# Axial attention on eight cores: the values product of 64-token lines spread over eight array tiles, its halves in two PSUM banks

### Which function is being tuned?

```
for l in (0, 1):  split x (4,128,128,32) into ll and three high bands (2x2 Haar)      # L0
ll  = ll + 0.25 * axial_attention(ll)                  # 32x32 tokens
for l in (1, 0):  hp = hp + gain * axial_attention(mix(hp));  x = inverse Haar(ll, hp)
#   axial_attention: for axis in (columns, rows):
#       X = layernorm(x); Q, K, V = X @ wq+bq, X @ wk+bk, X @ wv+bv        (4 heads of 32)
#       x = concat_heads(softmax(Q K^T / sqrt(32)) V) @ wp + bp
out = trend + irfft(einsum(rfft(x - trend)[:64], W))   # trend: moving average of 25      # L1
```

### What does the change do?

A fine unit's values product now puts the four lines on four column groups and the two key halves on the two row halves: eight different 64x32 tiles. The key halves go to two banks, `ps_pair`, whose banks are also `ps_u` and `ps_q`. `ps_u` takes the transposed tokens too, `ps_q` the queries. The copy to `u_t` reads both banks for fine units. New waits keep users of the shared banks apart. Fine and coarse units now have one layout of output weights. PE issues the transposed tokens ahead of the outputs; ScalarE copies the attended values and makes the deviations ahead of the exponentials; VectorE makes the variances ahead of the scaling of heads. Two of the late mode products are issued in step 48, into the score banks.

```diff
-        ps_q = pb("ps_q", [PART, 512])
-        ps_u = pb("ps_u", [PART, 512])
+        ps_pair = pb("ps_pair", [PART, 2, 512])
+        ps_u, ps_q = ps_pair[:, 0], ps_pair[:, 1]
...
 # VectorE, unit_step
+                if pair_at(n, SCALE) is not None:
+                    variances(pair_at(n, SCALE))
                 if segment_of(n - 3):
                     scale_heads(n - 3)
-                if pair_at(n, SCALE) is not None:
-                    variances(pair_at(n, SCALE))
...
 # ScalarE, copy_tokens, copy_attended, unit_step
-                nc.scalar.activation(z_t[:, p % 2], ps_q[:, 0:2 * PART], ACT.Identity, bias=1.0).then_inc(s_ztc, 1)
+                nc.scalar.activation(z_t[:, p % 2], ps_u[:, 0:2 * PART], ACT.Identity, bias=1.0).then_inc(s_ztc, 1)
...
+                if seg.fine:
+                    copy(u_t[:, u % 2].rearrange("p (h part q) -> p h part q", h=HEADS, part=2),
+                         ps_pair[:, :, 0:2 * PART].rearrange("p part (h q) -> p h part q", h=HEADS)).then_inc(s_uc, 1)
...
                     copy_transposed(n - 1)
-                if segment_of(n):
-                    exponentials(n)
                 if segment_of(n - 2):
                     copy_attended(n - 2)
                 if pair_at(n, SCALE) is not None:
                     deviations(pair_at(n, SCALE))
+                if segment_of(n):
+                    exponentials(n)
...
 # TensorE, transposed_tokens
-                before = min(first_unit(p) - TOKENS + 2, STEPS)
+                before = first_unit(p) - TOKENS - 2
                 if before > 0:
-                    pe.wait_ge(s_qc, before)
+                    pe.wait_ge(s_uc, before)
...
 # TensorE, queries
+                if u >= 4:
+                    pe.wait_ge(s_uc, u - 3)
...
 # TensorE, attended
+                pe.wait_ge(s_ztc, sum(first_unit(k) <= u + 2 + TOKENS for k in range(PAIRS)))
+                pe.wait_ge(s_qc, min(u + 4, STEPS))
...
-                        row, col = (HALF * (s % 2), 2 * k + s // 2) if g.fine else (0, CHUNK * k + s)
...
-                            keys, chans = slice(g.length * part, g.length * (part + 1)), slice(row + CH * part, row + CH * (part + 1))
-                            last = mm(ps_u[chans, g.asked * col:g.asked * (col + 1)], values[keys, p % VALUES, CHUNK * cp + s],
-                                      prob_t[keys, u % 2, asked], start=True, stop=True)
+                            keys = slice(g.length * part, g.length * (part + 1))
+                            if g.fine:
+                                to = ps_pair[CH * s:CH * (s + 1), part, 0:2 * PART].rearrange("p (h k q) -> p k h q", h=HEADS, k=g.chunks)[:, k]
+                            else:
+                                col = CHUNK * k + s
+                                to = ps_u[CH * part:CH * (part + 1), g.asked * col:g.asked * (col + 1)]
+                            last = mm(to, values[keys, p % VALUES, CHUNK * cp + s], prob_t[keys, u % 2, asked], start=True, stop=True)
...
 # TensorE, unit_step
+                if pair_at(n, TOKENS) is not None:
+                    transposed_tokens(pair_at(n, TOKENS))
                 if segment_of(n - 3):
                     outputs(n - 3)
-                if pair_at(n, TOKENS) is not None:
-                    transposed_tokens(pair_at(n, TOKENS))
...
-                if n == STEPS - 1:
-
-                    pe.wait_ge(s_qc, STEPS)
+                if n == STEPS:
+
+                    pe.wait_ge(s_sub, 2 * STEPS)
                     mode_dft_product(HEAD_GROUPS)
+                    mode_dft_product(HEAD_GROUPS + 1)
                 if n == STEPS + 1:
-
-                    pe.wait_ge(s_sub, 2 * STEPS)
-                    mode_dft_product(HEAD_GROUPS + 1)
                     mode_dft_product(HEAD_GROUPS + 2)
```

More of the change, by code:

```diff
@@ L228, in half_image @@
         w_score = sb("w_score", [PART, 2, HEADS, PART])
-        w_out_fine = sb("w_out_fine", [PART, HEADS, HEAD_OUT])
-        w_out_coarse = sb("w_out_coarse", [PART, 2, HEADS, HEAD_OUT])
+        w_out = sb("w_out", [PART, 2, HEADS, HEAD_OUT])
         low_weights = sb("low_weights", [PART, 2 * HEADS * CH])
@@ L290, in half_image @@
         ps_score = pb("ps_score", [PART, CHUNK, 512])
-        ps_q = pb("ps_q", [PART, 512])
         ps_out = pb("ps_out", [PART, 2, 512])
-        ps_u = pb("ps_u", [PART, 512])
-        low_products = [ps_u[:, 0:PART], ps_u[:, PART:2 * PART]]
-        ps_mode = lambda g: ps_q[:, :] if g == HEAD_GROUPS else ps_score[:, 2 + g % 2]
-        ps_spectral = lambda g: (ps_u[:, :], ps_out[:, 0])[g] if g < HEAD_GROUPS else (ps_q, ps_u)[g % 2][:, :]
+        ps_pair = pb("ps_pair", [PART, 2, 512])
+        ps_u, ps_q = ps_pair[:, 0], ps_pair[:, 1]
+        low_products = [ps_out[:, 0, 0:PART], ps_out[:, 0, PART:2 * PART]]
+        ps_mode = lambda g: ps_score[:, 2 + g % 2]
+        ps_spectral = lambda g: ps_out[:, g] if g < HEAD_GROUPS else (ps_q, ps_u)[g % 2]
         ps_image = [*(ps_score[:, s] for s in range(CHUNK)), ps_out[:, 0]]
@@ L481, in store_pair @@
                 if seg.length == HALF and not seg.rows:
-                    dst = fine[band].rearrange("q (h j w f) c -> h j w q (f c)", h=2, j=4, w=2)
+                    dst = fine[band].rearrange("q (h j f) c -> h j q (f c)", h=2, j=4)
                     for part in range(2):
-                        sp.dma_start(dst[part][j], ring[:, PART * part:PART * (part + 1)]).then_inc(done, 16)
+                        sp.dma_start(dst[part][j], half_rows(ring, part)).then_inc(done, 16)
                 elif seg.length == HALF:
@@ L513, in load_attention @@
                     row = HALF * n + QUARTER * part + 8 * j
-                    src = fine_out[band][j].rearrange("(part g) (w q) c -> part w g (q c)", part=2, w=4)[part]
+                    src = fine_out[band][j].rearrange("s (part cp q) c -> part cp s (q c)", part=2, cp=2)[part]
                     sp.dma_start(att_fine[row:row + 8, m], src).then_inc(s_fload[band], 16)
@@ L558, in _ @@
             nc.gpsimd.memset(w_score[:, :, :, :], 0.0)
-            nc.gpsimd.memset(w_out_fine[:, :, :], 0.0)
-            nc.gpsimd.memset(w_out_coarse[:, :, :, :], 0.0)
+            nc.gpsimd.memset(w_out[:, :, :, :], 0.0)
             nc.gpsimd.memset(ln_eps[:, :], LN_EPS)
@@ L712, in _ @@
             for part in range(UNITS):
-                rows, unit = slice(CH * part, CH * (part + 1)), 2 * (part % 2) + part // 2
-                nc.vector.memset(w_out_coarse[rows, :, :, AUG * part + CH:AUG * (part + 1)], 1.0 / CH)
-                nc.vector.memset(w_out_fine[rows, :, AUG * unit + CH:AUG * (unit + 1)], 1.0 / CH).then_inc(s_ones, 1)
+                rows = slice(CH * part, CH * (part + 1))
+                nc.vector.memset(w_out[rows, :, :, AUG * part + CH:AUG * (part + 1)], 1.0 / CH).then_inc(s_ones, 1)
             def add_trend(g):
@@ L774, in coarse_weights @@
                 rows, cols = slice(CH * part, CH * (part + 1)), slice(AUG * part, AUG * part + CH)
-                unit = 2 * (part % 2) + part // 2
-                nc.vector.tensor_copy(w_out_coarse[rows, HIGH, :, cols], w_out_fine[rows, :, AUG * unit:AUG * unit + CH])
                 nc.vector.tensor_scalar(w_score[rows, LOW, :, rows], by_head(low_weights[rows, 0:PART]), KD ** -0.5, None, ALU.mult)
-                nc.vector.tensor_copy(w_out_coarse[rows, LOW, :, cols], by_head(low_weights[rows, PART:2 * PART])).then_inc(s_wcoarse, 1)
+                nc.vector.tensor_copy(w_out[rows, LOW, :, cols], by_head(low_weights[rows, PART:2 * PART])).then_inc(s_wcoarse, 1)
             def coarse_work(step):
@@ L969, in copy_fine_weights @@
                 for part in range(4):
-                    rows, unit = slice(CH * part, CH * (part + 1)), 2 * (part % 2) + part // 2
+                    rows = slice(CH * part, CH * (part + 1))
                     copy(w_score[rows, HIGH, :, rows], by_head(ps_score[rows, 0, 0:PART]), KD ** -0.5)
-                    last = copy(w_out_fine[rows, :, AUG * unit:AUG * unit + CH], by_head(ps_score[rows, 1, 0:PART]))
+                    last = copy(w_out[rows, HIGH, :, AUG * part:AUG * part + CH], by_head(ps_score[rows, 1, 0:PART]))
                 last.then_inc(s_wcopy, 1)
@@ L1022, in copy_attended @@
                     act.wait_ge(s_out, u - 1)
-                copy(u_t[:, u % 2].rearrange("p (h w q) -> p h w q", h=HEADS, q=seg.queries),
-                     ps_u.rearrange("p (w h q) -> p h w q", h=HEADS, q=seg.queries)).then_inc(s_uc, 1)
+                if seg.fine:
+                    copy(u_t[:, u % 2].rearrange("p (h part q) -> p h part q", h=HEADS, part=2),
+                         ps_pair[:, :, 0:2 * PART].rearrange("p part (h q) -> p h part q", h=HEADS)).then_inc(s_uc, 1)
+                else:
+                    copy(u_t[:, u % 2].rearrange("p (h w q) -> p h w q", h=HEADS, q=seg.queries),
+                         ps_u.rearrange("p (w h q) -> p h w q", h=HEADS, q=seg.queries)).then_inc(s_uc, 1)
```

(14 more changed lines are left out.)

### What did one profiled run look like?

One profiled execution on the slowest core, in us unless ns is written; L12 is line 12 of the kernel. 1 busy time (PEld: TensorE's weight loads), 2 busy tenths in 40 slices (PEclk: granted clock), 3 DMA queues, 4 the chain that ended last, 5 costly groups with the idle time before them and its releaser, 6 DMA issues.

```text
span 297.8 us, 13572 instructions; the slowest of 8 cores (294.9 to 297.8 us)
## 1 busy us (share of the span) xinstructions
PE 269.2 (90%) x5736; PEld 228.6 (77%) x5736; DVE 241.2 (81%) x485; ACT 181.7 (61%) x375; POOL 154.7 (52%) x243
## 2 busy tenths in 40 slices
PE   0798599999979999999999999999799999979984
PEld 0687578787848787998887878898688888867973
DVE  2897988899989977677778788767867899896785
ACT  2934467766755767666566777666667768645312
POOL 6273346465516444664445546877656577416400
PEclk9999999999979999999999999999999999998999
DMA  6970000610000000000011212122213321120113
GB/s 145 235 98 2 4 2 2 135 43 13 17 18 3 21 22 13 12 18 23 20 28 23 35 39 39 37 53 54 44 29 74 47 46 28 35 67 23 36 30 143
DMA packets 38200, 13.09 MB, mean 44 GB/s; under 512 B 32283, under 2 KB 35867, under 8 KB 38140
## 3 DMA queue, kind: packets, MB, share of 16 engines
q1 hardware_dynamic: 38140, 12.22, 19.8%
HBM read 6.71 MB, written 4.19 MB: 37 GB/s over the span
## 4 chain that ended last, share of the span: by engine, by line
PE 86%; DVE 5%; issue 4%; ACT 2%; DMA 2%; SPq 0%; ACTq 0%
PE ps_q L1143 17%; PE ps_u L1209 16%; PE ps_out L1224 15%; PE ps_score L1188 14%; PE ps_score L1172 13%; PE ps_q L1129 3%; PE ps_score L1106 2%; DVE row_sums L844 2%; DMA narrow_in<-in_narrow 2%; DVE spectral L720 1%; PE ps_u L1117 1%; DVE row_max L729 1%; PE ps_q L1117 1%; DVE prob L739 1%; PE ps_score L1283 1%
## 5 line engine op out<-in xcount | busy, mean ns | idle before, releaser
L729 DVE TENSOR_REDUCE row_max<-ps_score 128x16 f32<-128x1024 f32 (+1 forms) x48 | 52.3, 1089 | 28.4 <-PE ps_score L1172 28.2
L929 ACT ACTIVATE prob_t<-ps_score 128x512 f32<-128x512 f32 x84 | 46.5, 595 | 31.7 <-PE ps_score L1188 29.7
L1143 PE MATMUL ps_q<-z_t,w_score 128*128 128x128 f32 x384 | 57.0, 291 | 3.0 <-issue 2.4
L615 POOL TENSOR_TENSOR z<-x_centered,x_rstd 128x256 f32<-128x256 f32 x32 | 19.8, 619 | 69.9 <-ACT x_rstd L1033 69.9
L1209 PE MATMUL ps_u<-prob_t,values 64*32 64x256 f32 (+3 forms) x1280 | 53.3, 300 | 0.0
L1188 PE MATMUL ps_score<-wide_in,prob 128*128 128x128 f32 x336 | 46.3, 278 | 7.5 <-issue 4.0
L1143 PEld LDWEIGHTS ps_q<-z_t,w_score 128*128 128x128 f32 x384 | 47.4, 194 | 6.7 <-issue 3.9
L929 ACT ACTIVATE q_t<-ps_q 128x512 f32<-128x512 f32 x48 | 28.7, 597 | 37.1 <-PE ps_q L1143 37.1
L1172 PEld LDWEIGHTS ps_score<-z_t,q_t 32*64 32x64 f32 x3072 | 38.2, 132 | 15.4 <-issue 14.8
L739 DVE TENSOR_TENSOR prob<-ps_score,row_max 128x512 f32<-128x512 f32 x72 | 46.4, 686 | 1.2
L1188 PEld LDWEIGHTS ps_score<-wide_in,prob 128*128 128x128 f32 x336 | 37.4, 143 | 11.8 <-issue 11.0
(11 more groups left out here) (113 smaller groups left out, 313.8 us busy)
## 6 DMA issues: line engine op xcount, KB each, us to landing
x_rows<-in_x SPq DMA_DIRECT2D x8, 256.0 KB, 6.5
fine<-out_ring SPq DMA_DIRECT2D x24, 64.0 KB
x_in<-fine SPq DMA_DIRECT2D x24, 64.0 KB, 2.8
out<-row_diffs SPq DMA_DIRECT2D x4, 256.0 KB, 2.5
fine_out<-out_ring SPq DMA_DIRECT2D x12, 64.0 KB
x_rows<-fine_out SPq DMA_DIRECT2D x24, 32.0 KB
coarse_rows<-low SPq DMA_DIRECT2D x4, 128.0 KB, 3.4
x_rows<-high SPq DMA_DIRECT2D x2, 256.0 KB, 4.2
```

The lines of the kernel that those rows point to most:

```text
L729: nc.vector.tensor_reduce(most, src, AX.X, ALU.max).then_inc(s_max, 1)
L929: copy = lambda out, src, scale=1.0: nc.scalar.activation(out, src, ACT.Copy, scale=scale)
L1143: last = mm(out, w_score[:, g.weights, head], tokens, start=True, stop=True)
```

### How long did it take before?

| what | value |
|---|---|
| median of 3 runs | 300.6 us (300.04 to 301.32) |
| profiled execution | 299.98 us, span of the slowest core 297.8 us |
| busy: PE, VectorE, ScalarE, GpSimd | 90%, 81%, 61%, 52% |
| chain that ended last, by engine | PE 86%, DVE 5%, issue 4%, ACT 2%, DMA 2% |
| PE ps_u L1209 (values product) in that chain | 16% |
| from scores to scores in the chain: fine columns, units 4 to 10 | 4.99 to 5.17 us |
| the same, coarse columns, from 113.82 us on | 4.21 and 4.51 us in turn |
| the same, fine rows, from 219.81 us on | 5.15 to 5.79 us |

### Did it help?

Run time went up by 2.2%.

The changed kernel took 307.39 us (median of 4 runs, 305.39 to 308.32) against 300.63 us for the kernel before: a ratio of 1.0215, with an interval of 1.0156 to 1.0274. It is slower by some 6.8 us.

The account below looks back on a forecast made before the run. A loop of 4.91 us beside TensorE's queue was taken to bound plain fine steps; fine columns 3, fine rows 1 and tail 0.6 us came off 300.6, giving 296.0 us, between 291.0 and 300.3.

Parts of the forecast that it names:

- the values product takes about half on eight tiles: TensorE, fine units: the product, 1.00 us in a fine step, takes about half, freeing 18 us over 36 units.
- most of the freed time is off the path: Plain fine steps: a second loop beside TensorE's queue, 4.91 us, lets the step fall only from 4.99 to about 4.91.
- 3 us from the fine columns: Fine columns: steps with transposed tokens, 5.1 to 5.2 us, can give 0.2; about 24 x 0.12 = 3 us.
- 1 us from the fine rows: 12 fine row steps of 5.15 to 5.8 us: excess partly VectorE's work and waits for loaded lines; gain 1 us.
- 0.6 us from the tail: Tail, where short products alternate with waits for the copy of attended values: gain about 0.6 us.
- the coarse units gain nothing: Coarse units keep their product: no gain, at worst 0.1 us each lost to queries waiting for copied values.
- A slower time, about 308 us: Token transposes: late z stalls each of some 28 pairs 0.43 us, 12 us in all; chance of slower 0.10.
- 4.6 us off in all: Whole kernel: fine columns, fine rows and tail sum to 3 + 1 + 0.6 = 4.6 us off 300.6.

### Why was the prediction wrong?

The main cause: in the fine rows (units 36 to 47, lines of 64 tokens) TensorE runs out of instructions. Its program comes in packets of 256 instructions, and the change moved the edge of a packet in most of these steps from the queries into the scores, right behind the shortened values product. There TensorE halted for about 1 us a step, and the eight steps from unit 39 to 47 took 49.2 us instead of 42.0 (median of the cores). With nothing changed but 192 instructions put ahead of the changed kernel, whose results nobody reads, it took 297.88 us instead of 307.39; no halt at an edge was left inside the scores on any core, and those eight steps took 40.3 us. With 36 such instructions the kernel before, its old product kept, went from 300.20 to 304.35 us.

How a halt comes about can be read from packets and chain together (core 0 of each kernel, us). The packet holds the instructions behind the edge; the halt lasts from the second column to the third; "moved 36" is the kernel before with the 36 added instructions:

```
kernel             packet sets out   edge reached   TensorE goes on
before                 218.94           221.18          221.49
before                 224.76           227.09          227.62
before, moved 36       225.26           227.11          227.67
before, moved 36       231.33           233.00          233.51
changed                222.63           224.23          225.25
changed                228.63           230.51          231.51
```

From a packet's start to the first instruction behind the edge it was 2.2 to 2.9 us in both kernels. The packet itself took only 0.9 to 1.6 us of it: at every halt of over 0.25 us on these cores TensorE went on 1.2 to 1.6 us after the packet had landed, and often it had landed before the edge was reached. In the fine rows the packet sets out, as a rule, with the values product or within the transposes just ahead of it. In the kernel before, a product of 1.0 us, scores of 0.84 us and some queries lay between it and the edge, 2.2 to 2.4 us in three of four cases, so only 0.1 to 0.5 us was left over. In the changed kernel the product takes about half, and the edge comes before the scores are done: 1.6 to 1.9 us at seven of nine edges on core 0, and 0.6 to 1.0 us of halt. On the slowest core the idle engine cost more than its halt. After one of 2.12 us there the granted clock stood at 0.50, the lower level of 1.2 GHz, and the queries took 2.00 us for 1.09. The chain of that core, and then its windows (us; busy time and count of each engine; granted clock; DMA share; GB/s):

```profile
218.84 0.79 PE ps_score L1177 x41
219.62 2.12 issue
221.74 0.43 PE ps_score L1177 x14
222.17 2.00 PE ps_pair L1148 x8
```

```profile
216.00:219.00 3.00, 2.71 (x66) 2.19 (x72) 2.91 (x8) 2.12 (x5) 1.48 (x4) 1.00 0.39 61
222.20:224.50 2.30, 2.30 (x11) 2.30 (x12) 2.24 (x3) 0.29 (x1) 0.79 (x2) 0.50 0.44 70
227.00:230.00 3.00, 2.71 (x109) 2.40 (x88) 1.85 (x5) 2.73 (x7) 1.85 (x3) 1.00 0.23 76
```

The steps of the prediction, one by one:

- That the values product takes about half on eight tiles: right, roughly. It shows 0.66 us for 1.07. The Trainium skill, "TensorEngine Tiling (Array Packing)", section Tiling Modes, lists eight tiles of 64x32 that work independently; the trace agrees with the shorter product.
- That most of the freed time is off the path, because a loop through the score banks (scores, maximum, transposes, copy, next scores) bounds a plain fine step at 4.91 us: right in kind. The step measured 4.95, and the freed time became a wait of the scores for the copy of the transposed weights: 9.7 us in 33 steps, where it had been 0.2 us, once.
- 3 us from the fine columns: too much. They gave 1.7 us (114.5 to 112.8 over 22 steps, median of the cores): a plain step fell by 0.05 us, and one with transposed tokens by 0.1 (median of these steps 5.08 to 4.98) and not by 0.2.
- 1 us from the fine rows, whose excess was put down to VectorE's work and waits for loaded lines: this step failed, and it set the sign. In place of the gain, the eight steps from unit 39 lost 7.2 us (42.0 to 49.2). The gaps ahead of, among and behind the queries there in the kernel before (1.61, 0.31, 0.53 and 0.12 us on core 0) were the same halts at the edges of packets: they lie 256 instructions apart, and 228 added instructions ahead of the kernel before took 1.9 us off it (300.19 to 298.34 us). The sum counted neither the 46 added semaphore instructions, which moved the edges, nor that a faster stretch leaves a packet less time to arrive.
- 0.6 us from the tail: not seen. From the scores of unit 47 to the end it was 34.9 us before and 35.2 after (median of the cores), and with the edges moved by 228 and 192 instructions 35.1 and 34.9. That the coarse units gain nothing was right: units 16 to 24 took 35.4 us before and 35.5 after.
- A slower time, about 308 us, if the normalised tokens z come too late for their transposes: not the mechanism that struck, and it is chance that its time lies near the measured 307.39. In the step shown z was ready at 65.35 us, and the transposes start at 65.55 us, right behind the queries; on no core do they wait for z.
- 4.6 us off in all: with hardly a halt in either kernel (at most 0.5 us on any core in units 36 to 47) the change was worth 0.46 us on the slowest core, 297.88 us with 192 instructions added against 298.34 for the kernel before with 228, and the intervals of their ratios overlap. In the spans of all cores over all these runs it is 1.2 us (medians 293.2 and 294.4).

The Trainium skill, "Runtime: NRT & Kernel Launch", section Instruction fetch mechanics, states that an engine's instructions are refilled in blocks of 16 KiB, 256 instructions, by the sequencer's own DMA queue, and that the cost of crossing a block's edge is "mostly hidden". The traces agree with the block: packets of 16,384 bytes, and halts 256 instructions apart. With the cost they agree in the fine columns, where on core 0 of either kernel no edge shows a halt; in the fine rows an edge cost up to 2.1 us, and the measurement decides.

Left open: why the packet sets out so late in the fine rows, and what passes between its landing and the next instruction. Load on the DMA engines is not needed for it: on core 0 of the changed kernel TensorE passed edges at 243.75 and 250.00 us, the next packets set out 3.6 and 3.5 us later with the DMA engines 1% and 3% busy in between, and halts of 0.94 and 0.68 us followed. Whether row loads add to it elsewhere was not tried.

### What carries over to other kernels?

A pause that the profile calls "issue" in the midst of products that wait for nothing is to be checked against the count of instructions: here pauses 256 apart were the program's own arrival, and no dependency of the kernel. A change that adds waits or shortens a dense stretch of TensorE moves work against these edges; before it is judged, both kernels should be timed with the edges moved by some added instructions, or the placement of the edges (here some 9 us) is taken for the change (here about 1 us). And a shorter product is worth little beside a loop of nearly the same length: a plain step went from 4.99 to 4.95 us, and the rest of the freed time became a wait.

### What did the runs show of the hardware?

- TensorE's program arrives in packets of 16,384 bytes; the edges, and the halts at them, lie 256 instructions apart (9147, 9403, 9659 and 9915), semaphore instructions included.
- From a packet's start to the next instruction after a halt of over 0.25 us it took 2.2 to 3.1 us, and from its landing 1.2 to 1.6 us; the packet itself took 0.9 to 1.6 us.
- 36 instructions put ahead of the kernel before cost 4 us of 300 (ratio 1.0161), and 228 of them gained 2 us (0.9939).
- After a halt of 2.12 us the granted clock was 0.50 in the stretch from 222.2 to 224.5 us, and 1.00 again from 227 us on.
